# Layer 0 of a graph network on one core: the second stream of graphs runs half an iteration behind the first

**Profile.** One profiled execution on the slowest core, in us unless ns is written; L12 is line 12 of the kernel. 1 busy time (PEld: TensorE's weight loads), 2 busy tenths in 40 slices (PEclk: granted clock), 3 DMA queues, 4 the chain that ended last, 5 costly groups with the idle time before them and its releaser, 6 DMA issues. The chain is left out here.

```text
span 2312.1 us, 27252 instructions
## 1 busy us (share of the span) xinstructions
PE 1805.4 (78%) x7726; PEld 1236.7 (53%) x7726; DVE 1455.3 (63%) x6371; ACT 1227.2 (53%) x3035; POOL 275.7 (12%) x263
## 2 busy tenths in 40 slices
PE   3555455569889989988898810988876999999999
PEld 2444444446565646564655510655533677776776
DVE  7999999647877787787878797666655122111220
ACT  3444444456566565756676501777775444444442
POOL 1000000011310221121212201221200000000000
PEclk9999999979999999999999965999987999999999
DMA  3000000010000000000000000000022000000000
GB/s 151 1 1 1 1 1 1 1 42 0 1 1 1 1 0 1 1 1 1 1 1 1 1 0 6 37 37 37 37 84 81 10 19 19 19 10 19 19 19 19
DMA packets 14198, 39.39 MB, mean 17 GB/s; under 512 B 2784, under 2 KB 5216, under 8 KB 13664
## 3 DMA queue, kind: packets, MB, share of 16 engines
q1 hardware_dynamic: 14048, 37.65, 4.5%
HBM read 20.86 MB, written 16.78 MB: 16 GB/s over the span
## 5 line engine op out<-in xcount | busy, mean ns | idle before, releaser
L1321 ACT ACTIVATE layer_gates<-layer_bank,layer_gate_bias 128x256 f32<-128x256 f32 (+2 forms) x624 | 330.6, 557 | 127.2 <-PE layer_bank L1257 116.8
L1257 PE MATMUL layer_bank<-layer_state,layer_w_hh 128*128 128x256 f32 (+2 forms) x768 | 272.4, 436 | 0.0
L1048 ACT ACTIVATE layer_normed<-network_x,layer_norm_shift,layer_norm_scale 128x128 f32<-128x128 f32 x400 | 165.5, 480 | 128.7 <-DVE layer_norm_shift L1040 128.7
L2003 PE MATMUL layer_bank<-layer_mixed,layer_w 128*128 128x512 f32 x512 | 223.5, 592 | 0.0
L1255 PE MATMUL layer_bank<-layer_nodes_by_two,layer_w_ih 128*128 128x512 f32 x416 | 194.7, 602 | 8.3 <-DVE layer_nodes_by_two L1416 4.9
L303 PE MATMUL reduction_ps_x<-reduction_spread 128*128 128x128 f32 (+62 forms) x252 | 87.2, 444 | 135.8 <-DVE reduction_spread L392 131.9
L1257 PEld LDWEIGHTS layer_bank<-layer_state,layer_w_hh 128*128 128x128 f32 x768 | 145.3, 189 | 67.2 <-issue 30.6
L1034 POOL TENSOR_TENSOR layer_norm_scale<-layer_norm_variance,constant_neg_half 128x8 f32<-128x8 f32 x52 | 92.5, 1779 | 629.7 <-DVE layer_norm_variance L1029 629.7
L1255 PE MATMUL layer_bank<-layer_nodes_by_three,layer_w_ih 128*128 128x336 f32 x352 | 134.7, 482 | 31.7 <-DVE layer_nodes_by_three L1424 26.6
L2003 PEld LDWEIGHTS layer_bank<-layer_mixed,layer_w 128*128 128x128 f32 x512 | 95.5, 190 | 111.4 <-issue 111.4
L2120 DVE COPY layer_last<-layer_bank 128x512 f32<-128x512 f32 x32 | 22.1, 690 | 210.6 <-PE layer_bank L2014 210.6
(11 more groups left out here) (375 smaller groups left out, 3822.1 us busy)
## 6 DMA issues: line engine op xcount, KB each, us to landing
x_kept<-network_x SPq DMA_DIRECT2D x16, 512.0 KB, 2.6
network_x<-x_kept SPq DMA_DIRECT2D x16, 512.0 KB, 3.5
result<-network_x SPq DMA_DIRECT2D x32, 256.0 KB, 2.0
layer_w_ih<-in_w_ihT SPq DMA_DIRECT2D x1, 1024.0 KB, 4.9
layer_w_hh<-in_w_hhT SPq DMA_DIRECT2D x1, 1024.0 KB, 7.0
layer_w<-in_l_w SPq DMA_DIRECT2D x1, 512.0 KB, 4.3
layer_w<-in_l_w SPq DMA_DIRECT2D x1, 256.0 KB, 4.1
layer_wg<-in_wg SPq DMA_DIRECT2D x2, 64.0 KB, 5.9
```

The source lines that it names most:

```text
L1048: ins = self.nc.scalar.activation(out[:, b, :], x[:, b, :], ACT.Relu, bias=self.shift[s][:, b:b + 1], scale=self.scale[s][:, b:b + 1])
L1257: mm = MM(out, w_hh[:, p - 1, q * P:(q + 1) * P], state[s][:, 0:columns_of(p)], start=False, stop=True)
L1321: activated[s].done(A(gate[s][:, q, 0:n], tile(s, ("gate", *step, q))[:, 0:n], ACT.Tanh if q == 2 else ACT.Sigmoid, bias=bias[:, k:k + 1]) ...
L2003: mm = MM(to[:], w2[:, k, m * P:(m + 1) * P], T2[s][:, k, :, :], start=(k == 0), stop=(k == 1))
```

**Starting point.**

- time, median of 3 runs: 2315.14 us (2311.68 to 2315.72)
- the profiled execution: 2313.83 us, span 2312.1 us
- span: TensorE (PE), VectorE (DVE), ScalarE (ACT), GpSimd (POOL) busy: 78%, 63%, 53%, 12%
- 620 to 740 us (inside layer 0): PE busy: 107.40 of 120 us, granted clock 0.97
- the same stretch: DVE, ACT, POOL busy: 88.55, 76.18, 22.73 us
- 860 to 980 us: PE, DVE, ACT busy: 111.21, 85.02, 77.15 of 120 us, clock 0.97

**Computes.**

```python
h = jnp.maximum(_layernorm(x, axis=-1), 0.0)
# x = x + layer0(h):
h = jax.nn.relu(jnp.einsum('ts,bsh->bth', adj, x @ Wg0 + bg0))
h = jax.nn.relu(jnp.einsum('ts,bsh->bth', adj, h @ Wg1 + bg1))
for p in range(1, MAX_SKIP + 1):            # MAX_SKIP = 4
    nw = Tv // p
    wins = h[:, :nw * p, :].reshape(Bv * nw, p, Hd)
    last = _lstm_last(Wih[p - 1], Whh[p - 1], bih[p - 1], bhh[p - 1], wins)
    idx = jnp.arange(nw) * p + (p - 1)
    h = h.at[:, idx, :].set(last.reshape(Bv, nw, Hd))
# one step of _lstm_last:
g = x_t @ Wih.T + h @ Whh.T + bias
i, f, gg, o = jnp.split(g, 4, axis=-1)
c = jax.nn.sigmoid(f) * c + jax.nn.sigmoid(i) * jnp.tanh(gg)
h = jax.nn.sigmoid(o) * jnp.tanh(c)
```

**Change tried.** The units of an iteration are numbered 0 to 15: lin0, lin1, agg1, the 11 steps, mix0, mix1 (with back). A common schedule walks over slots; in each, the first stream does unit u and the second does the unit eight numbers behind, which belongs to the iteration before where u is under 8. Every engine's program is generated from it. Of 16 slots six hold a step of each stream, ten hold a step of one and a front or mix unit of the other. The first 8 slots have the first stream alone, the last 8 the second. ScalarE does the gates of the step, then the front unit, then the tanh of the cell. VectorE does the front unit, then the cell, search steps, in one slot the statistics of the other stream's next graphs (`look`), then the state. The search's tables become regular paces. The arithmetic stays the same.

```diff
@@ -1162,11 +1161,21 @@
         raise_all(nc, credit, [st for group in (tile_ready, activated, combined, mixed_ready, mixed_copied, *norm.steps)
                                for st in group])
 
-        def iterations(engine, work):
-
-            for i in range(0, ITERATIONS - 1):
-                work(i, i + 1)
-            work(ITERATIONS - 1, None)
+        units = ["lin0", "lin1", "agg1", *lstm, "mix0", "mix1"]
+        UNITS, OFFSET = len(units), len(units) // 2
+        assert len(S) * ITERATIONS == ROUNDS * CHUNKS
+
+        def schedule():
+
+
+            for at in range(-3, ITERATIONS * UNITS + OFFSET):
+                now = []
+                for s in S:
+                    i, u = divmod(at - s * OFFSET, UNITS)
+                    if 0 <= i < ITERATIONS or (i == -1 and u >= UNITS - 3):
+                        now.append((s, i, units[u]))
+                beside = [(s, i, u) for s, i, u in now if i < 0 or not isinstance(u, tuple)]
+                yield at, beside, [unit for unit in now if unit not in beside]
 
         block = ctx.enter_context(nc.Block())
...
@@ -1182,96 +1191,91 @@
             search.first(pool)
             for s in S:
                 norm.invert_deviation(pool, 0, s)
-            for r in range(0, ROUNDS):
-                for part in range(2):
-
-                    for s in S:
-                        norm.invert_deviation(pool, r * 2 + part + 1, s)
-                    for q in range(CHUNKS // 2):
-                        search.count_chunk(pool, r, part * (CHUNKS // 2) + q)
+            for half in range(ITERATIONS * len(S)):
+                i, s = divmod(half, len(S))
+                if i + 1 < ITERATIONS:
+                    norm.invert_deviation(pool, i + 1, s)
+                search.count_chunk(pool, half // CHUNKS, half % CHUNKS)
 
         @block.tensor
...
-            def mix(n):
-
+            def mix(s, n, h):
+
+                if h == 0:
+                    norm.wait(pe, n, s)
+
+                before = mixed_copied[s].after(n, 0) if h else mixed_copied[s].after_last(n, 1)
+                pe.wait_ge(mixed_copied[s].sem, before)
+                for b in range(HALF):
+                    mm = MM(mixed_bank[s][:, b * P:(b + 1) * P], H[s][:, h * HALF + b, :], g["adjT_by_four"][:],
+                            start=True, stop=True)
+                mixed_ready[s].done(mm, h)
+
+            def front(s, i, name):
                 for h in range(2):
-                    for s in S:
-                        if h == 0:
-                            norm.wait(pe, n, s)
-
-                        before = mixed_copied[s].after(n, 0) if h else mixed_copied[s].after_last(n, 1)
-                        pe.wait_ge(mixed_copied[s].sem, before)
-                        for b in range(HALF):
-                            mm = MM(mixed_bank[s][:, b * P:(b + 1) * P], H[s][:, h * HALF + b, :], g["adjT_by_four"][:],
-                                    start=True, stop=True)
-                        mixed_ready[s].done(mm, h)
-
...
-            def work(i, following):
-
-                for s in S:
-                    for h in range(2):
-                        wait_for_bank(pe, i, tile_ready[s], ("lin0", h), reader[s])
...
+            def gates(s, i, step):
+                p, j, h = step
+                if p == 1:
...
+            for at, beside, steps in schedule():
+                for s, i, unit in beside:
+                    if unit in ("lin0", "lin1", "agg1"):
+                        front(s, i, unit)
+                    if unit == "mix0" and i + 1 < ITERATIONS:
+                        mix(s, i + 1, 0)
+                    if unit == "mix1":
+                        if i + 1 < ITERATIONS:
+                            mix(s, i + 1, 1)
+                        if i >= 0:
+                            back(s, i)
+                for s, i, step in steps:
+                    gates(s, i, step)
 
         @block.scalar
...
+            def copy_mixed(s, n, h):
+                act.wait_ge(mixed_ready[s].sem, mixed_ready[s].after(n, h))
+                mixed_copied[s].done(A(G[s][:, h * HALF:(h + 1) * HALF, :], as_graphs(mixed_bank[s][:]),
+                                       ACT.Copy), h)
+
+            def front(s, i, unit):
+                if unit == "lin0":
                     for h in range(2):
                         act.wait_ge(combined[s].sem, combined[s].after(i, ("bias0", h)))
                         half = M[s][:, h * HALF:(h + 1) * HALF, :]
                         activated[s].done(A(half, half, ACT.Relu), ("relu0", h))
-                for s in S:
+                if unit == "agg1":
                     for h in range(2):
                         wait_tile(i, s, ("agg1", h))
                         activated[s].done(A(half_nodes(s, h), as_graphs(tile(s, ("agg1", h))[:]), ACT.Relu), ("relu1", h))
-                for step in lstm:
-                    p, j, h = step
-                    n = columns_of(p)
...
+            def gates(s, i, step):
+                p, j, h = step
+                n = columns_of(p)
+                for q in gates_of(j):
+                    if step == (1, 0, 1):
...
+            def finish(s, i, step):
+                n = columns_of(step[0])
+                act.wait_ge(combined[s].sem, combined[s].after(i, ("cell", *step)))
...
+                if i + 1 < ITERATIONS and step in apply_beside:
+
+                    norm.scale_and_shift(act, i + 1, s, group_of(X, i + 1, s), H[s], apply_beside[step])
+
+            for at, beside, steps in schedule():
+                if beside and steps:
+                    gates(*steps[0])
+                    front(*beside[0])
+                    finish(*steps[0])
+                else:
+                    for unit in beside:
+                        front(*unit)
+                    for unit in steps:
+                        gates(*unit)
+                        finish(*unit)
 
...
-            for s in S:
-                norm.take_moments(dve, 0, s, group_of(X, 0, s))
-            for s in S:
-                norm.take_shift(dve, 0, s)
+            norm.take_moments(dve, 0, 0, group_of(X, 0, 0))
+            norm.take_shift(dve, 0, 0)
             search.begin_round(dve, 0)
-            for r in range(0, ROUNDS):
-                for part in range(2):
-                    i = r * 2 + part
-
-                    ahead = [group_of(X, (i + 1) & (ITERATIONS - 1), s) for s in S]
-                    for s in S:
...
+            def front(s, i, unit):
+                if unit == "lin0":
+                    for h in range(2):
+
+                        wait_tile(i, s, ("lin0", h))
+                        combined[s].done(V.tensor_tensor(
...
+                    for h in range(2):
+                        wait_tile(i, s, ("back", h))
+                        x = half_of(X, i, s, h)
+                        combined[s].done(V.tensor_tensor(x, x, as_graphs(tile(s, ("back", h))[:]), ALU.add),
+                                         ("add", h))
+
+            def cell_of(s, i, step):
+                p, j, h = step
+                n = columns_of(p)
+                wait_act(i, s, ("gate", *step, 2))
+                if j == 0:
...
+            def state_of(s, i, step):
+                p, j, h = step
+                n = columns_of(p)
+                wait_act(i, s, ("tanh", *step))
...
+
+            paces = {"alone": (2,) * 8, "paired": (1, 2, 1, 2, 1, 2, 1, 2, 1, 2, 1), "last": (2, 2, 2, 2, 2, 2, 2, 2, 0, 0, 0)}
+            place = [0, 0]
+
+            def look(s, i):
+
+                if i + 1 < ITERATIONS:
+                    norm.take_moments(dve, i + 1, s, group_of(X, i + 1, s))
+
+            def searching(at):
+
+
+                half = at // OFFSET
+                if at < 0 or half >= len(S) * ITERATIONS:
+                    return
+                if place[0] != half:
+                    place[:] = half, 0
+                r, q = divmod(half, CHUNKS)
+                pace = paces["alone" if half == 0 else "last" if q == CHUNKS - 1 else "paired"]
+                search.advance(dve, r, pace[place[1]])
+                place[1] += 1
+                if place[1] == len(pace):
+                    assert search.at == (q + 1) * CHUNK
+                    if q == CHUNKS - 1:
                         search.join_halves(dve, r)
                         search.end_round(dve, r)
                         search.begin_round(dve, r + 1)
-                    for s in S:
-                        for h in range(2):
-                            wait_tile(i, s, ("back", h))
-                            x = half_of(X, i, s, h)
-                            combined[s].done(V.tensor_tensor(x, x, as_graphs(tile(s, ("back", h))[:]), ALU.add),
-                                             ("add", h))
+
+            for at, beside, steps in schedule():
+                for s, i, unit in beside:
+                    if i >= 0 or unit == "mix0":
+                        front(s, i, unit)
```

(126 more changed lines are left out.)

130 lines of the change are left out of this document (40 added, 90 removed).

**Forecast.** TensorE was taken to bound layer 0. Half iterations (+56 us) and lone ends (+20) sum to +76 us, of which about half, +40, was taken: 2355 us predicted, range 2275 to 2420, chance of slower 0.61.

**Outcome.** New time over old: 1.0784, so slower.

The changed kernel takes 2495.57 us (median of 4 runs, 2494.15 to 2496.56) against 2314.29 us before: ratio 1.0784, 95% interval [1.0766, 1.0803], that is 181 us slower.

The account below looks back on a forecast made before the run.

Parts of the forecast that it names:

- TensorE bounds layer 0 and idles about 11 us per iteration: Layer 0, 104 us per iteration: TensorE is the limit; about 11 us idle per iteration, 88 us in all, could be won.
- A front unit of 1.9 us matches the bare tail of a step of 1.8 us, and ScalarE's two front activations add 1.3 us to the tail: Slots with one LSTM step: the other stream's front unit covers the bare tail; front activations before the tanh lengthen it 1.3 us.
- A half iteration idles about 9 us, against 5.5 before: Layer 0, TensorE: waits in single slots and at the mix give +3.5 us per half iteration, x 16 = +56 us.
- 3 us in the slot of the statistics: One slot of each half iteration: TensorE idles 3 us, as VectorE's statistics of 2.5 us stand before the state.
- 1.5 us where the mix waits for the last normalisation: The mix, in each half iteration: TensorE idles 1.5 us until the last normalisation is done.
- 1.2 us in each of four other single slots: Four further slots with one LSTM step, in each half iteration: TensorE idles 1.2 us in each.
- About 10 us idle at each end, 20 us in all: First and last half iterations, which one stream runs alone: nothing is covered, about 10 us idle each, +20 us.
- The waits will overlap and the old barriers go, so take half of 76 us: Whole sum: some waits overlap and the front block's old barriers go, so +76 us is cut to about half, +40.
- The unhalved sum: Layer 0's two loss terms, +56 us for the half iterations and +20 us for the ends: +76 us before halving.

**Why the change cost 181 us, and where the prediction went wrong.**

The main cause is the offset itself. Before, both streams were in the same LSTM step, and the gate matmuls of one (3.6 to 7.0 us in every step but a window's first) ran while ScalarE and VectorE finished the other. With the offset, ten of sixteen slots hold a step of one stream only, and beside it a front unit of about 2 us on TensorE. The new code with the offset set to zero, and the search and the statistics placed to suit, took 2331.96 us, against 2495.57 with the offset and 2314.09 before.

How it costs: in such a slot there is one chain, gates on TensorE, gate functions and tanh on ScalarE, cell and state on VectorE, and what the engines' queues hold beside it mostly falls into it. TensorE's idle time in the seven iterations from the first one's first step to the last one's rose from 75 to 184 us. Four parts could be told apart.

- The front unit covers the chain badly. It waits for ScalarE's front activations of the slot before, and these stand behind the gates: 45 us of waits in layer 0. With the search left out in both kernels the changed one was 151 us slower; with the front activations moved ahead of the gates as well, 78 us.
- The ends. The first half iteration has only the first stream, the last only the second. Layer 0 grew by 198 us, of which the seven full iterations explain 140 and the ends 58, 33 of them idle time of TensorE.
- VectorE's other work, which now stands between a lone step's cell and its state. Leaving the eigenvalue search out of both kernels shrank the distance from 181 to 151 us. Eight waits at the ends of the search's rounds are 42.7 us; they are 4.5 to 6.9 us long. Behind the statistics of the next graphs TensorE waits thirteen times 3.08 us, where the same slot without statistics waits 0.64; with the state written ahead of search and statistics those waits went, but others came, and the kernel took 2457.35 us.
- Longer matmuls. The same matmuls took 44 us more in the whole span, 32 of them in the seven iterations, where the granted clock fell from 0.97 to 0.94.

These parts overlap and do not add up: moving ScalarE's front activations ahead of the gates gave 18 us with the search in place and 74 without it.

Point by point:

- "TensorE bounds layer 0 and idles about 11 us per iteration": right. It idled 75 us in seven iterations of the kernel before.
- "A front unit of 1.9 us matches the bare tail of a step of 1.8 us, and ScalarE's two front activations add 1.3 us to the tail" (the tail runs from the last gate matmuls to the step's state): this step of the mechanism failed. The front activations were there, 1.14 us in a slot traced around 800 us, but the front unit was taken as work that is ready to run. It is itself released by those activations. In that slot the second stream's lin1 unit waited 1.24 us, until 801.95; after its 2 us the gates began at 803.80, just behind the state (803.69), which VectorE's search steps had held up. So there the late front unit and the late state cost the same time once. With the search gone the late front unit costs time of its own: moving the front activations ahead of the gates then gave 74 us. Waits of front units for ScalarE were 45 us, and no term of the sum stood for them.
- "A half iteration idles about 9 us, against 5.5 before": too small. It idles 13.1 us (184 us in fourteen), against 5.4. That is 108 us more in seven iterations, where +3.5 us a half iteration gives 49.
- "3 us in the slot of the statistics": right, 3.08 us in each of the thirteen slots that have them. "1.5 us where the mix waits for the last normalisation": right in size, 1.7 us on average, but only once an iteration.
- "1.2 us in each of four other single slots": too small, and blind to the ends of the search's rounds. The step behind (3,0,0) waited 2.07 us in nearly every half iteration, since in that slot VectorE does the additions of back, the search steps and the rescaling of a chunk before the state. At the end of a round it waited 4.5 us (three times) and 6.9 us (once), and the step behind (2,0,0), otherwise 1.32 us in the second stream, 5.36 us (three times) and 6.25 us (once). The one behind (4,0,0) waited 2.4 us in the first stream.
- "About 10 us idle at each end, 20 us in all": too small by more than half. TensorE was idle about 22 us in each of the two stretches, 33 us more than in what they replace, and longer busy as well: the ends cost 58 us. A lone stream mostly has no front unit to run either: its last steps (4,j,0) take 5.25 us with 1.53 us of waiting, and until the second stream's first step (567 us) the granted clock was 0.78.
- "The waits will overlap and the old barriers go, so take half of 76 us": wrong, and nothing had been measured for it. The two waits of the old front block did go (13.9 and 11.0 us before, 1.4 us after), and some waits do overlap, as the 18 and the 74 us show; still each part came out larger than its whole term: 108 us of idle time against 49 in seven iterations, 33 against 20 at the ends. The unhalved sum, 2391 us, would have been about 100 us short even so.
- The clock had no term. As TensorE's idle time in seven iterations rose from 75 to 184 us, its granted clock fell from 0.97 to 0.94 and the matmuls took 32 us more, 44 in the span. Not all of this is the clock: without the search and with the front activations first it was 1.00, and they still took 6 us more than those of the kernel before without the search. After the waits of 3.08 and 2.37 us, pairs of matmuls with 256 columns took 1.06 us at a granted clock of 0.50; later in the same step 0.59 us at 1.00. The Trainium skill, "TensorE: Matmul & The Clock Gate", section "What's actually happening", has the clock at two levels, 1.2 GHz after idling and 2.4 GHz when busy; these rows agree, with granted clocks of 0.50 and 1.00.

The direction was right; the size was off by a factor of four and a half (+41 forecast, +181 measured), outside the range. The step that failed is the front unit counted as ready cover: its own waits, 45 us, had no term. The other misses are the search in the single slots, the ends (58 us against 20), the clock, and the halving of the sum. What stays open is how much of the 45 us would have stood behind another one anyway, and how the 25 us of longer busy time at the ends split between moved front units and slower matmuls. The three kernels without the search ran once each, so their differences are good to some microseconds only.

**What to carry to other kernels.**

When two streams share in-order engines, run beside each other the parts in which one stream's matmuls are longer than the other's tail through ScalarE and VectorE; a short unit that itself waits on the same queues is a poor cover. Before counting a unit as cover, look up what releases it, and where in its queue that releaser stands. A stagger also costs its offset at both ends: here half an iteration alone at each end cost 58 us with only eight iterations to pay for it. And look behind the mean of a group of waits: here 44 waits of 2.4 us hid eight of 4.5 to 6.9 us with a cause of their own.

**What the runs showed of the hardware.**

VectorE instructions with two inputs from SBUF were stretched while GpSimd's two-input instructions ran. In the changed kernel a product of 128x336 that takes 0.51 us elsewhere took 1.94 (VectorE, then GpSimd):

```profile
861.03 1.94 DVE L1406 TENSOR_TENSOR layer_cell<-layer_gates,layer_cell 128x336 f32<-128x336 f32 x1 [0.64 <-ACT layer_gates L1324]
863.00 0.51 DVE L1409 TENSOR_TENSOR layer_cell<-layer_cell,layer_cell_input 128x336 f32<-128x336 f32 x1
...
859.88 2.72 POOL L620 TENSOR_TENSOR section_agreement_counts<-section_agreement_counts,multisection_agreements 128x1024 f32<-128x1024 f32 x1
```

It ended 0.4 us after GpSimd's instruction (862.97 and 862.60). This fits the Trainium skill, "SBUF — State Buffer", "Who interferes with whom": a VectorE instruction with two SBUF inputs contends with a GpSimd instruction that reads SBUF, and the ports that they share are an exclusive lock. The state of 128x512 at the end of a round, 0.69 us elsewhere, took 2.48 us and ended 0.5 us after GpSimd's instruction, in each of the four rounds. The kernel before has such rows too, one of 2.63 us at 766.42, but there the other stream's matmuls run meanwhile.

Leaving the search out, with its work on both engines, made the kernel before 106 us faster. 83 of them are in the seven iterations: 57 us less idle time of TensorE and 26 us less busy time, with the granted clock up from 0.97 to 1.00. The waits alone do not show what such work costs; here the matmuls ran slower as well.
